# A decoder layer on eight cores: contiguous query quarters, and another order of TensorE's first products

## What was changed

The host stores `sq` as four arrays, one for each quarter, and `skv` as two, so each of these loads reads one contiguous piece of memory; what lands in SBUF is the same. On TensorE the four mask products move from behind the key product to the very start, between 4 and 3 products on zeros (before: 10 products on zeros and no mask there), and `self_queries(0)` and `self_queries(1)` move from behind the turn of the padded keys to ahead of it. The second half of the turned x goes to bank 5 in place of bank 4, and the products on zeros to bank 6 in place of bank 7.

```diff
-            sp.dma_start(raw[0][:, keys_half], weights["skv"][:, keys_half]).then_inc(ld_sk, 16)
+            sp.dma_start(raw[0][:, keys_half], weights["skv"][0]).then_inc(ld_sk, 16)
             for k, done in enumerate(ld_sq):
                 quarter = slice(k * CHUNK // 4, (k + 1) * CHUNK // 4)
-                sp.dma_start(raw[slot("sq")][:, quarter], weights["sq"][:, quarter]).then_inc(done, 16)
-            sp.dma_start(raw[0][:, values_half], weights["skv"][:, values_half]).then_inc(ld_w[0], 16)
+                sp.dma_start(raw[slot("sq")][:, quarter], weights["sq"][k]).then_inc(done, 16)
+            sp.dma_start(raw[0][:, values_half], weights["skv"][1]).then_inc(ld_w[0], 16)
...
-            pe.wait_ge(v_const, 1)
-            warm_up(10, bank[7], zeros_r)
-
-            pe.wait_ge(g_const, 4)
-            turn_centred(1, (0, 4))
-            pe.wait_ge(ld_sk, 16)
...
-            self_keys_values(0, bank[2], pe_sk)
...
+            pe.wait_ge(v_const, 1)
+            warm_up(4, bank[6], zeros_r)
             pe.wait_ge(a_const, 2)
             for j in range(4):
                 mask(j)
+            warm_up(3, bank[6], zeros_r)
+
+            pe.wait_ge(g_const, 4)
+            turn_centred(1, (0, 5))
+            pe.wait_ge(ld_sk, 16)
+            self_keys_values(0, bank[2], pe_sk)
+            for k in range(2):
+                pe.wait_ge(ld_sq[k], 16)
+                self_queries(k)
+
             pe.wait_ge(v_krot, 1)
...
-            pe.wait_ge(ld_sq[0], 16)
-            self_queries(0)
-            pe.wait_ge(ld_sq[1], 16)
-            self_queries(1)
             pe.wait_ge(v_qrot, 1)
             turn_self_queries(0)
...
-            centred(1, xT_f, (0, 4))
+            centred(1, xT_f, (0, 5))
...
-            .reshape(P, KC, SG, P).transpose(0, 2, 1, 3).reshape(P, -1),
-        "skv": _np.concatenate([rows_of(given["L0_attn_Wk"].T), rows_of(given["L0_attn_Wv"].T)], axis=1),
+            .reshape(P, KC, SG, P).transpose(2, 0, 1, 3).reshape(SG, P, -1),
+        "skv": _np.stack([rows_of(given["L0_attn_Wk"].T), rows_of(given["L0_attn_Wv"].T)]),
```

## The program it belongs to

```python
x = x + self_attention(layernorm(x), Wq, Wk, Wv, Wo)     # 32 query heads, 8 key heads, depth 16
x = x + cross_attention(layernorm(x), ctx, ...)          # 32 heads, 4 key heads, depth 128
x = x + ffn(layernorm(x), ...)                           # 512 -> 1024 -> 512, and routed latents

q = (x @ Wq.T).reshape(b, t, 32, 16).transpose(0, 2, 1, 3)
k = (x @ Wk.T).reshape(b, t, 8, 16).transpose(0, 2, 1, 3)
q = q * cos + rotate_half(q) * sin
k = k * cos + rotate_half(k) * sin
scores = einsum('bhgtd,bhkd->bhgtk', q, k) / sqrt(16)
attn = softmax(where(causal, scores, lowest))
```

## Baseline

| what | value |
|---|---|
| time, median of 3 runs | 148.36 us (148.29 to 148.48) |
| span of the profiled execution, slowest core (4) | 146.2 us |
| spans of all cores | 145.7 to 146.2 us |
| mean granted TensorE clock of the cores | 0.990 to 1.000 |
| busy: TensorE, VectorE, ScalarE, GpSimd | 95%, 74%, 72%, 58% of the span |
| chain that ended last: TensorE, VectorE, ScalarE | 89%, 7%, 1% |
| landing after issue, x and a query quarter (median) | 3.4 us, 7.3 us |

### Its profile

How to read it: one execution, slowest core, us unless ns; L and a number is a source line. 1 busy time by engine, 2 the same in 40 slices (tenths; PEclk the granted TensorE clock), 3 DMA queues, 4 the chain that set the end, 5 groups by cost and what they waited for, 6 DMA issues and landing times.

```text
span 146.2 us, 2379 instructions; the slowest of 8 cores (145.7 to 146.2 us)
## 1 busy us (share of the span) xinstructions
PE 139.0 (95%) x810; PEld 114.3 (78%) x810; DVE 108.8 (74%) x209; ACT 105.9 (72%) x258; POOL 84.6 (58%) x84
## 2 busy tenths in 40 slices
PE   7899999999999999999999999999999999999960
PEld 5586865588888888887888888888888787879960
DVE  0524999496944857999898797788888987895433
ACT  4112899793758698899998998899999871877200
POOL 3200999994069496424763636715656683999401
PEclk9999999999999999999999999999999999999999
DMA  4899999996252799990982955929529790000002
GB/s 140 119 392 376 305 343 352 219 184 232 87 195 92 217 276 269 316 361 2 260 305 90 278 220 209 280 89 272 238 87 256 265 374 25 4 0 0 0 0 72
DMA packets 5339, 28.50 MB, mean 195 GB/s; under 512 B 592, under 2 KB 848, under 8 KB 2384
## 3 DMA queue, kind: packets, MB, share of 16 engines
q1 hardware_dynamic: 5328, 28.36, 61.5%
HBM read 28.10 MB, written 0.26 MB: 194 GB/s over the span
## 4 chain that ended last, share of the span: by engine, by line
PE 89%; DVE 7%; ACT 1%; issue 1%; DVEq 0%
PE bank L443 15%; PE bank L448 15%; PE bank L444 15%; PE bank L431 9%; PE bank L702 4%; PE bank L462 3%; PE bank L712 3%; PE bank L688 2%; PE bank L687 2%; PE bank L708 2%; PE bank L691 2%; PE bank L623 2%; PE bank L709 2%; PE bank L519 2%; PE bank L503 2%; PE bank L574 1%
## 5 line engine op out<-in xcount | busy, mean ns | idle before, releaser
L366 POOL TENSOR_TENSOR lo_w<-raw,hi_w 128x512 fp32r<-128x512 f32 (+1 forms) x53 | 70.9, 1360 | 36.2 <-DVE lo_w L1026 26.6
L852 ACT ACTIVATE hi_w<-raw 128x512 fp32r<-128x512 f32 (+1 forms) x84 | 47.2, 638 | 0.0
L1026 DVE TENSOR_TENSOR lo_w<-raw,hi_w 128x512 fp32r<-128x512 f32 x39 | 30.0, 806 | 0.0
L443 PE MATMUL bank<-hi_w,xTh 128*128 128x512 f32 (+1 forms) x52 | 20.9, 404 | 0.2 <-ACT xTh L852 0.2
L444 PE MATMUL bank<-lo_w,xTh 128*128 128x512 f32 (+1 forms) x52 | 19.9, 384 | 0.0
L448 PE MATMUL bank<-hi_w,xTl 128*128 128x512 f32 (+1 forms) x52 | 18.3, 386 | 0.0
L959 ACT ACTIVATE x_p<-bank,x_nb 128x256 f32<-128x256 f32 x32 | 14.8, 475 | 2.3 <-DVE x_nb L1187 2.2
L1187 DVE TENSOR_REDUCE x_nb<-bank 128x2 f32<-128x512 f32 x16 | 11.0, 689 | 6.2 <-PE bank L691 6.1
L443 PE MATMUL bank<-hi_w,OTh 128*128 128x512 f32 (+1 forms) x36 | 13.8, 387 | 0.0
L1026 DVE TENSOR_TENSOR PTl<-bank,PTh 128x512 fp32r<-128x512 f32 x16 | 10.7, 686 | 4.0 <-ACT PTh L852 3.8
L444 PE MATMUL bank<-lo_w,OTh 128*128 128x512 f32 (+1 forms) x36 | 13.1, 370 | 0.0
(11 more groups left out here) (154 smaller groups left out, 295.1 us busy)
## 6 DMA issues: line engine op xcount, KB each, us to landing
raw<-w_q_dram SPq DMA_DIRECT2D x8, 1024.0 KB, 11.6
raw<-w_o_dram SPq DMA_DIRECT2D x8, 1024.0 KB, 9.9
raw<-w_up_dram SPq DMA_DIRECT2D x2, 1024.0 KB, 8.2
raw<-w_dn_dram SPq DMA_DIRECT2D x2, 1024.0 KB, 9.2
raw<-w_sq_dram SPq DMA_DIRECT2D x4, 256.0 KB, 7.3
raw<-w_xk_dram SPq DMA_DIRECT2D x1, 1024.0 KB, 10.1
raw<-w_xv_dram SPq DMA_DIRECT2D x1, 1024.0 KB, 12.7
raw<-w_so_dram SPq DMA_DIRECT2D x1, 1024.0 KB, 15.2
```

Source lines behind the costliest of these rows:

```text
L366: gp.tensor_tensor(lo_w[s][:, tile(c, t)], raw[s][:, tile(c, t)], f32(hi_w[s][:, tile(c, t)]), ALU.subtract).then_inc(g_wlo, 1)
L443: pe.matmul(dst, l, hi_w[s][:, cols], start=start and n == 0, stop=False)
L852: return act.activation(dst, src, ACT.Copy, scale=scale)
L1026: return dve.tensor_tensor(dst, src, f32(hi_part), ALU.subtract)
```

## Forecast, written ahead of the run

The prediction took a dependency chain to bound the opening: first scores at 9.11 + 0.3 + 1.72 = 11.1 us, so 12.47 - 11.1 - 0.2 = about 1.2 us gained from 148.4 us, giving 147.2 us, range 146.5 to 148.0.

## On the chip

New time over old: 0.9936, so faster.

The comparison of changed kernel and kernel before gives a ratio of 0.9936, 95% interval 0.9908 to 0.9964: about 0.95 us less, 147.4 us for the 148.36 us of before.

What follows compares the result with a forecast made beforehand.

Steps and rivals of the forecast that it cites:

- A chain across engines sets the opening: Kernel opening: only a dependency chain sets its end, first score product at 12.47 us; TensorE 95% busy behind, gain kept whole.
- VectorE's idle of 1.64 us: Between rotated keys (9.11 us) and first query product (10.75 us) VectorE idles; moving two query products ahead removes it.
- From the start of the first query's rotation to the first scores it takes 1.72 us: Opening, after the first query product arrives: 12.47 - 10.75 = 1.72 us to the first score product, kept in the new path.
- The second quarter lands just in time: Query-weight load in the opening: lands at 9.0 to 9.8 us, costing 0.1 to 0.4 us unless contiguous quarters arrive sooner.
- the path to the other side that the prediction named: Opening: quarters land 1 us later than taken, TensorE holds back the turned keys, time stays at 148.4 us; slower 0.06.
- the deducted 0.2 us: Opening: amount taken off the gain in the sum 12.47 - 11.1 - 0.2, beside a quarter-landing cost of 0.1 to 0.4 us.
- The turn of x comes 0.3 us later for the eleventh product: Kernel start: eleven 512-column products instead of ten precede the turn of x, delaying it 0 to 0.45 us, say 0.3.
- the sum put the start of the query rotation at 9.41 us: Opening on VectorE: rotated keys at 9.11 us plus 0.3 us delay, the first two terms of the new path.

## Review

### Why the prediction was right, and which of its terms were off

The forecast was 147.2 us, 1.2 us less; measured were about 0.95 us less, 147.4 us. The mechanism that was forecast is there, but the number came out close partly by luck: one term was 0.5 us too small and two others together about 0.4 us too large, as the points below show. "Key product" is the product of x with the key weights, "first scores" the first score product; a quarter is one of the four loads of the query weights. Point by point:

**A chain across engines sets the opening, and its gain is kept to the end: right.** The step said that TensorE hardly waits behind the first scores, so what the opening gains stays. On one core the first scores started 1.24 us sooner and the span was 1.2 us shorter; on another 0.62 and 0.7 us. From the first scores to the last instruction it takes 133.6 to 133.9 us before the change, after it and in every variant, on all 44 profiled cores with a mean granted clock of 0.99 or more.

**VectorE's idle of 1.64 us goes: right.** With the query products ahead of the turn of the keys, VectorE goes from the rotated keys straight on to the first query: it starts at 8.68 us, right after the last step of the keys' rotation at 8.45 us. With the masks ahead but the query products behind the turn of the keys the idle of 1.64 us came back, TensorE waited 1.05 us for the rotated keys where the masks had stood, and the kernel took 0.9989 of the time before (0.9971 to 1.0007).

**From the start of the first query's rotation to the first scores it takes 1.72 us, as before: this is the term that was mis-sized.** It was taken from the old order, in which VectorE was the last to be ready. Measured is 10.92 - 8.68 = 2.24 us, 0.5 us more. The new path through TensorE and ScalarE was not added up at all, and a misread count hid its length: the prediction took the two query products for half of a 1.95 us group of 16 matmuls, but the 16 are exactly these two products, since each of their eight matmuls (float32, 128 columns) stands in the trace as two instructions, while the products on zeros and the masks stand there as one each. They hold TensorE for 1.78 us, so the keys are turned only from 9.4 us on, and ScalarE's copy of them (0.60 us) runs from 10.01 us, behind VectorE's rotation of the first query, whose last step started at 9.27 us. The path changed engines: from VectorE to TensorE and ScalarE. Two facts show it: the chain of the changed kernel has no VectorE piece there, and putting the four masks, 0.93 us of TensorE work, back behind the query products made key product to first scores 0.94 us longer (4.30 to 5.24 us).

**The second quarter lands just in time, at a cost of 0.1 to 0.4 us, unless the contiguous layout helps: the cost with the old layout was put too low, and without the new layout there is no gain.** With the new order and the old layout every core waited for a quarter, 0.24 to 1.88 us, and the kernel took 1.002 of the time before (0.9995 to 1.0044): the path to the other side that the prediction named is what happens without the new layout. The cost was read from one core, core 4, and there it was right, a wait of 0.24 us; but eight cores must all have their quarters, and the latest sets the time. With the contiguous layout the quarters landed after 6.2 to 7.2 us (core medians) in the first profile of the changed kernel and after 6.1 to 6.6 us in the second, in place of 6.4 to 8.1 us. Neither profile names a wait for a quarter on any core, though on two cores of the first the two query products took 2.12 and 2.13 us in place of 1.95 us, so that at most some 0.2 us may hide there. On most cores the deducted 0.2 us was not paid.

The Trainium skill, "DMA: Bandwidth & Descriptors", section "Latency and other measured facts", tells of copies between HBM tensors that run at 207 GB/s with a row pitch of 512 KiB and slow down at 2 MiB and more, and names a contiguous layout as one cure. The pitch here is 8 KiB, far below, and the trace still shows sooner landings; why, no run here shows.

**The turn of x comes 0.3 us later for the eleventh product: right in direction, its size is open.** The key product started at 7.03 us (median of eight cores) with eleven products and at 6.60 us with ten in the same batch, but over all profiles the medians are 6.71 to 7.03 us with eleven and 6.60 to 6.80 us with ten; x lands at its own time, and hides part of it. Where TensorE had no wait for x and its products kept their spacing of 0.43 us to the last, the turn of x started at 5.90 us with eleven (11 cores) and at 5.47 or 5.48 us with ten (4 cores). So the price is up to one such spacing.

The masks add no more than that in their new place, because they stand where products on zeros stood. The four take 1.71 us there on core 6, 0.43 us each:

```profile
3.12 1.71 PE bank L488 x4
```

Put back behind the query products, the same four took 0.93 us, 0.23 us each. The Trainium skill, "TensorE: Matmul & The Clock Gate", section "Wait — 56ns, not 53.3ns?", gives 426.7 ns for 512 columns at 1.2 GHz and 215.7 ns at 2.4 GHz; the early spacing agrees with the lower level and the later one is near the higher, although the profile's column of the granted clock shows 1.00 for both stretches.

**What made the number come out close.** On core 4, the core of the forecast, the sum put the start of the query rotation at 9.41 us and the first scores at 11.3 us; measured were 9.15 us and 11.38 us (first profile of the changed kernel, where this core's granted clock is 1.00 up to 10 us). The start came 0.26 us sooner than forecast, the 0.2 us for the quarter was not paid, and the 0.5 us of the new path took both back. That these errors cancelled is luck. Core 4 gained 1.09 us; the median core gained less, 12.16 to 11.34 us in the second profile of the changed kernel, and the time 0.95 us.

**The main cause of the outcome** is that three edits meet: the query products fill the time in which VectorE rotates the keys, the masks are out of TensorE's way there, and the contiguous quarters are there in time. Key product to first scores fell from 5.49 to 4.30 us, 1.19 us; a later start of the key product takes some tenths back, and 0.9 us is left in the median span (146.0 to 145.1 us). Each part without its partners gave nothing or almost nothing: order without layout 1.002 (0.9995 to 1.0044), layout without order 0.9993 (0.9982 to 1.0004), masks without the query products 0.9989 (0.9971 to 1.0007), and query products without the masks' move left 145.8 us of span for the 146.0 us of before. For this last one there are spans and no ratio.

### What to carry to other kernels

When work is moved into an engine's wait, add up that engine's new work as well as the wait that goes: the path may pass to it. Count what a row holds from the program before halving it. Moving a product forward makes its load's landing matter that never mattered before, and on eight cores the latest landing counts, so read the landing on every core, not on one. Before trusting a sum that came out close, check its terms one by one: here a term 0.5 us too small and two too large nearly cancelled.

### What the runs showed of the hardware

Eight cores reading 256 KB quarters of 2 KB rows at a pitch of 8 KB had them after 6.4 to 8.1 us (core medians, kernel before) and 6.6 to 8.6 us (new order, old layout); as contiguous pieces the same quarters came after 5.5 to 6.4 us (old order) and 5.5 to 7.2 us over all six profiles with that layout, with the same issue times. So the two ranges overlap, and it is the late end that went. The spread between the cores of one execution, 1.7 us and 2.0 us with the pitch, was 0.5 to 1.2 us without it. The cause of this was not looked for.

Four products of 512 columns took 1.71 us between 3 and 5 us of the kernel and 0.93 us between 9 and 11 us, at the same granted clock of 1.00 in the profile.
